# Half-column sums over edges, a reshared prologue and later background pieces in a graph-network kernel

### What does this kernel compute?

```python
xn = layernorm(x)                                   # 3125 x 256
y0, y1 = x0 @ lin1_w0 * a / 8, x1 @ lin1_w1 * a / 8   # projection of xn's parts, a: one number per node
h = silu(edge_scalars @ fc_w1 / sqrt(8)) * 1.679    # 53125 x 64
w_a, w_b, w_c, w_d = split(h @ fc_w2 / 8)           # 4 x 64 per edge
mid0 = w_a * y0[src] * ea0
mid1 = w_b * einsum('euc,ec->eu', y1[src], ea1) / sqrt(3)
mid2 = (w_c * y0[src])[:, :, None] * ea1[:, None, :]
mid3 = (w_d * ea0)[:, :, None] * y1[src]
agg  = segment_sum(concat(mid0, mid1, mid2, mid3), dst) / sqrt(20)   # edges are sorted by dst
x = x + gnn(agg) + attention(xn); x = x + experts(layernorm(x))
```

### Which lines change?

The prologue's normalised rows move from GpSimd to VectorE, all copies of projected rows to ScalarE, and the split of the edge scalars (`es_hi`, `es_in_f`) from ScalarE and VectorE to GpSimd. In `sums`, each tile's four matmuls with 128 weight columns and 96 moving columns become eight with 64 weight columns: one with 72 moving columns and seven with 24, the lower half of the weights to partitions 0 to 63 and the upper half to 64 to 127; the copy out becomes one instruction in place of two. The background pieces of the attention stand one turn later, and the inverse norms one turn behind their square roots (the same shifts stand in the TensorE and ScalarE functions, which the diff below leaves out with the plain renaming of semaphores). The block ends without a drain of GpSimd.

```diff
@@ -243,11 +243,11 @@
         HALVES = 2 * EDGE_TURNS
-        K0 = NT + 2
-        OM0 = K0 + 6
-        OM_BATCHES = ((0, 10, OM0 + 5), (10, 20, OM0 + 10), (20, NT, OM0 + 15))
-
-        block = ctx.enter_context(nc.Block())
+        K0 = NT + 3
+        OM0 = K0 + 7
+        OM_BATCHES = ((0, 9, OM0 + 5), (9, 18, OM0 + 9), (18, NT, OM0 + 13))
+
+        block = ctx.enter_context(nc.Block(no_gpsimd_drain=True))
         @block.sync
...
@@ -335,15 +332,11 @@
             nc.gpsimd.memset(zT[:, 0:4], 0.0).then_inc(S["zeroed"], 1)
-            for t in range(NT):
-                if t % TB == 0:
-                    pool.wait_ge(S["rstd_ready"], t // TB + 1)
-                if t >= 8:
-                    pool.wait_ge(S["xT_ps"], t - 7)
-                nc.gpsimd.tensor_scalar(xn[:, t % 8, :], resid[:, t, :], mv_x[:, t, 0:1], n_rstd[:, t:t + 1],
-                                        ALU.subtract, ALU.mult).then_inc(S["xn_ready"], 1)
-
+            pool.wait_ge(S["es_raw_in"], 16)
+            nc.gpsimd.tensor_copy(es_hi.bitcast(F32R), es_in_f).then_inc(S["es_split"], 1)
             pool.wait_ge(S["es_split"], 1)
+            nc.gpsimd.tensor_tensor(es_in_f.bitcast(F32R), es_in_f, es_hi, ALU.subtract).then_inc(S["es_split"], 1)
+            pool.wait_ge(S["es_split"], 2)
             for part, rows in ((es_hi, es_hl[0:8, :]), (es_in_f, es_hl[8:16, :])):
                 pool.dma_start(rows.rearrange("r e -> (r e)").rearrange("(p f) -> p f", p=P),
                                part).then_inc(S["es_stored"], 16)
...
@@ -454,11 +447,8 @@
                     root(t // TB + 1)
                 if t < NT:
                     x_transposed(t)
-                if t > 0 and (t - 1) % 2 == 0:
+                if t > 0:
                     y_evacuated(t - 1)
-                if t == 11:
-                    act.wait_ge(S["es_raw_in"], 16)
-                    A.copy(es_hi.bitcast(F32R), es_in_f).then_inc(S["es_hi_made"], 1)
             act.wait_ge(S["size_ready"], 1)
             A.activation(n_norm, n_size, ACT.Sqrt, scale=float(D)).then_inc(S["norm_ready"], 1)
             act.wait_ge(S["cols_ready"], 1)
...
@@ -468,9 +458,7 @@
                 act.wait_ge(S["sel_done"], g + 1)
                 if g >= 2:
                     act.wait_ge(S["added"], g - 1)
-                bank = ps[:, 4 + b, 0:8 * WIN].rearrange("p (q w) -> p q w", q=8)
-                A.copy(stage[0:64, b], bank[0:64, 0:4])
-                A.copy(stage[64:128, b], bank[64:128, 4:8]).then_inc(S["z_evac"], 1)
+                A.copy(stage[:, b], ps[:, 4 + b, 0:4 * WIN].rearrange("p (q w) -> p q w", q=4)).then_inc(S["z_evac"], 1)
             def silu_ops(s, n=CHUNK):
...
@@ -627,24 +609,15 @@
                 link(last)
                 V.tensor_scalar(n_var[:, tiles], mv_x[:, tiles, 1], EPS, None, ALU.add).then_inc(S["var_ready"], 1)
                 dve.wait_ge(S["std_ready"], i + 1)
-                V.reciprocal(n_rstd[:, tiles], n_std[:, tiles]).then_inc(S["rstd_ready"], 1)
-
-            statistics(0)
-            statistics(1)
-            dve.wait_ge(S["node_a_in"], 16)
-            for t in (1, 3):
-                y_evacuated(t)
-            statistics(2)
-            for t in (5, 7, 9):
-                y_evacuated(t)
-            statistics(3)
-            for t in (11, 13):
-                y_evacuated(t)
-            statistics(4)
-            dve.wait_ge(S["es_hi_made"], 1)
-            V.tensor_tensor(es_in_f.bitcast(F32R), es_in_f, es_hi, ALU.subtract).then_inc(S["es_split"], 1)
-            for t in range(15, NT, 2):
-                y_evacuated(t)
+                link(V.reciprocal(n_rstd[:, tiles], n_std[:, tiles]))
+                for t in range(i * TB, (i + 1) * TB):
+                    if t >= 8:
+                        dve.wait_ge(S["xT_ps"], t - 7)
+                    V.scalar_tensor_tensor(xn[:, t % 8, :], resid[:, t, :], mv_x[:, t, 0:1], bc(n_rstd[:, t], 1, D),
+                                           ALU.subtract, ALU.mult).then_inc(S["xn_ready"], 1)
+
+            for i in range(NODE_TURNS):
+                statistics(i)
             dve.wait_ge(S["later_in"], 16 * 14)
             dve.wait_ge(S["consts_in"], 16)
...
@@ -823,38 +796,38 @@
                     k_maximum(i - 1)
                 if i >= TB and i % TB == 0 and i // TB <= NODE_TURNS:
                     q_maximum(i // TB - 1)
-                if i > TB and i % TB == 1 and i // TB <= NODE_TURNS:
+                if i > TB and i % TB == 2 and i // TB <= NODE_TURNS:
                     q_summed(i // TB - 1)
                 if i == NT + 1:
                     k_bound()
                 if K0 <= i < K0 + 3:
                     k_shifted(2 * (i - K0))
-                if i == K0 + 3:
+                if i == K0 + 4:
                     k_valid()
-                if i == K0 + 4:
+                if i == K0 + 5:
                     context_normal()
-                if i == K0 + 5:
+                if i == K0 + 6:
                     context_turned()
-                if i == K0 + 6:
+                if i == K0 + 7:
                     mixing()
-                for b in range(3):
-                    if i == OM_BATCHES[b][2]:
-                        om_inverse(b)
             def background_2(i):
                 if i == 1:
                     raise_flag()
                 if i >= TB and i % TB == 0 and i // TB <= NODE_TURNS:
                     q_shifted(i // TB - 1)
-                if i > TB and i % TB == 1 and i // TB <= NODE_TURNS:
+                if i > TB and i % TB == 2 and i // TB <= NODE_TURNS:
                     q_normal(i // TB - 1)
                 if K0 <= i < K0 + 3:
                     k_shifted(2 * (i - K0) + 1)
                 for b in range(3):
                     first, end, turn = OM_BATCHES[b]
-                    t = first + 2 * (i - turn)
+                    per_turn = 2 if b < 2 else 4
+                    t = first + per_turn * (i - turn - 1)
+                    if i == turn + 1:
+                        om_inverse(b)
                     if first <= t < end:
-                        om_summed(t, min(t + 2, end))
+                        om_summed(t, min(t + per_turn, end))
             low_part(0)
             for i in range(EDGE_TURNS):
...
@@ -1127,13 +1094,17 @@
                 pe.wait_ge(S["prod_ready"], g + 1)
                 if g >= 2:
                     pe.wait_ge(S["z_evac"], g - 1)
-                bank = ps[:, 4 + b, 0:16 * WIN].rearrange("p (r q w) -> p r q w", r=2, q=8)
+                bank = ps[:, 4 + b, 0:4 * WIN].rearrange("p (q w) -> p q w", q=4)
+                low, high = bank[0:MUL], bank[MUL:2 * MUL]
                 for j in range(GT):
                     m = sel[:, s, b * GT + j]
-                    T.matmul(bank[:, 0, 3:7], prod[:, b, j, 0:P], m, start=(j == 0), stop=False, skip_group_check=True)
+                    part = prod[:, b, j].rearrange("p (c a u) -> p c a u", c=4, a=2)
+                    end = j == GT - 1
+                    T.matmul(low[:, 3], part[:, 0, 0, :], m[:, 0], start=(j == 0), stop=False, skip_group_check=True)
+                    T.matmul(high[:, 0:3], part[:, 0, 1, :], m[:, 1:4], start=(j == 0), stop=False, skip_group_check=True)
                     for c in range(1, 4):
-                        last = T.matmul(bank[:, :, c - 1:8:8 - c], prod[:, b, j, c * P:(c + 1) * P], bc(m[:, 0:c + 1:c], 1, 2),
-                                        start=False, stop=(j == GT - 1 and c == 3), skip_group_check=True)
+                        T.matmul(low[:, c - 1], part[:, c, 0, :], m[:, 0], start=False, stop=end, skip_group_check=True)
+                        last = T.matmul(high[:, 3], part[:, c, 1, :], m[:, c], start=False, stop=end, skip_group_check=True)
                 last.then_inc(S["sel_done"], 1)
             def qkv(t):
```

More of the change, by code:

```diff
@@ L219, in program @@
         S = {}
-        for name in """consts_in wys_in wqkv_in later_in es_raw_in es_hi_made es_split es_stored zeroed zero_in edges_in node_a_in
+        for name in """consts_in wys_in wqkv_in later_in es_raw_in es_split es_stored zeroed zero_in edges_in node_a_in
             dve_chain act_chain turn_dve turn_pe turn_act turn_pool turn_sp
-            var_ready std_ready rstd_ready size_ready norm_ready cols_ready wy_scaled prepared xn_ready xT_ps xT_sb y_ps y_act y_dve
+            var_ready std_ready size_ready norm_ready cols_ready wy_scaled prepared xn_ready xT_ps xT_sb y_ps y_sb
             resid_ready qkv_ps qkv_sb kmax_run q_sub q_exp qn_ready qT_ps qT_sb kmaxT_ps kdiag kmax_b k_sub k_exp k_masked
@@ L273, in _ @@
             for t in range(NT):
[L274 to L277, removed]
+                sp.wait_ge(S["y_sb"], t + 1)
                 sp.dma_start(y_v[:, t, :], ysb[:, t % 8, :]).then_inc(y_stored[t % 8], 16)
@@ L442, in y_evacuated @@
                     act.wait_ge(y_stored[t % 8], 16 * (t // 8))
-                A.activation(ysb[:, t % 8, :], ps[:, 2 + 5 * (t // 2 % 2), 0:256], ACT.Identity,
```

(27 more changed lines are left out.)

### What does the profiler show before the change?

One profiled execution on the slowest core, in us unless ns is written; L12 is line 12 of the kernel. 1 busy time (PEld: TensorE's weight loads), 2 busy tenths in 40 slices (PEclk: granted clock), 3 DMA queues, 4 the chain that ended last, 5 costly groups with the idle time before them and its releaser, 6 DMA issues. The chain is left out here.

```text
span 1077.8 us, 18335 instructions
## 1 busy us (share of the span) xinstructions
PE 956.7 (89%) x6037; PEld 835.0 (77%) x6037; DVE 677.9 (63%) x1776; ACT 397.5 (37%) x996; POOL 554.6 (51%) x538
## 2 busy tenths in 40 slices
PE   6738989989898989999899898999973899999995
PEld 3628989989897989999899797899963566666664
DVE  5545877778777788698689797823231144444444
ACT  1513455544555455545545543312121222222210
POOL 7944766757666667577667575401214222223331
PEclk9868989999899999999989898957555899999998
DMA  8293333333333333334334332231130333333300
GB/s 311 98 342 97 112 89 101 104 84 111 88 102 89 104 96 104 94 109 116 111 84 116 87 113 82 80 113 65 61 129 31 116 120 120 118 118 136 111 18 9
DMA packets 57061, 115.50 MB, mean 107 GB/s; under 512 B 15483, under 2 KB 35429, under 8 KB 54535
## 3 DMA queue, kind: packets, MB, share of 16 engines
q0 software_dynamic: 24528, 66.46, 20.9%
q1 hardware_dynamic: 30102, 44.33, 12.9%
q10 hardware_dynamic: 2336, 3.53, 0.9%
HBM read 95.56 MB, written 21.77 MB: 109 GB/s over the span
## 5 line engine op out<-in xcount | busy, mean ns | idle before, releaser
L358 POOL DMA_INDIRECT rows_buf<-y_dram,idx_sb x416 | 416.8, 1002 | 220.5 <-DVE rows_buf L717 113.2
L1135 PE MATMUL ps<-sel,rows_buf 128*128 128x96 f32 x2496 | 360.5, 282 | 0.0
L1135 PEld LDWEIGHTS ps<-sel,rows_buf 128*128 128x128 f32 x2496 | 325.8, 199 | 0.0
L717 DVE TENSOR_TENSOR rows_buf<-ps,rows_buf 128x384 f32<-128x384 f32 x416 | 210.3, 547 | 0.0
L1111 PE MATMUL ps<-fc_r,h_r 128*128 128x256 f32 x832 | 159.2, 315 | 29.7 <-DVE h_r L698 29.7
L1133 PE MATMUL ps<-sel,rows_buf 128*128 128x96 f32 x832 | 162.4, 278 | 7.3 <-DVE rows_buf L717 7.0
L1111 PEld LDWEIGHTS ps<-fc_r,h_r 128*128 128x128 f32 x832 | 124.1, 198 | 42.2 <-DVE h_r L698 33.0
L1133 PEld LDWEIGHTS ps<-sel,rows_buf 128*128 128x128 f32 x832 | 135.4, 197 | 14.5 <-DVE rows_buf L717 11.6
L713 DVE TENSOR_TENSOR rows_buf<-ps,rows_buf 128x256 f32<-128x256 f32 x208 | 88.0, 423 | 89.9 <-PE ps L1111 82.4
L472 ACT COPY stage<-ps 64x96 f32<-64x96 f32 x208 | 48.1, 231 | 247.8 <-PE ps L1135 247.0
L1362 PE MATMUL ps<-xT,zT 128*128 128x256 f32 (+1 forms) x512 | 111.9, 379 | 0.0
(11 more groups left out here) (184 smaller groups left out, 1109.0 us busy)
## 6 DMA issues: line engine op xcount, KB each, us to landing
rows_buf<-in_w SPq DMA_DIRECT2D x8, 1024.0 KB, 4.7
xT<-in_w SPq DMA_DIRECT2D x8, 1024.0 KB, 5.0
es_r<-es_hl SPq DMA_DIRECT2D x208, 32.0 KB
rows_buf<-y_dram,idx_sb POOLq DMA_INDIRECT x416
buf_dram<-zT SPq DMA_DIRECT2D x1, 4080.0 KB
es_hl<-kvq POOLq DMA_DIRECT2D x2, 1696.0 KB, 8.1
zT<-buf_dram SPq DMA_DIRECT2D x8, 408.0 KB, 6.2
resid<-in_x SPq DMA_DIRECT2D x5, 640.0 KB, 14.7
```

The costliest lines, as they stand in the source:

```text
L358: pool.indirect_dma_start(xg[:, g % 4, j, :], None, y_dram[:], bass.IndirectOffsetOnAxis(ap=idx_sb[:, g, j:j + 1], axis=0)).then_inc(rows_ ...
L717: last = V.tensor_tensor(prod[:, b, j, 128:512].rearrange("p (c a u) -> p c a u", c=3, a=2), bc(w[:, j, 128:256].rearrange("p (a u) -> p a ...
L1135: last = T.matmul(bank[:, :, c - 1:8:8 - c], prod[:, b, j, c * P:(c + 1) * P], bc(m[:, 0:c + 1:c], 1, 2), start=False, stop=(j == GT - 1 a ...
```

### How long did it take before?

| what | value |
|---|---|
| time, median of 3 runs | 1081.46 us (1081.2 to 1081.58) |
| profiled execution: its own time, its span | 1079.58 us, 1077.8 us |
| busy over the span: PE, PEld, DVE, ACT, POOL | 89%, 77%, 63%, 37%, 51% |
| 400 to 700 us, inside the edge loop: PE, PEld, DVE, ACT, POOL busy | 280.5, 272.6, 247.4, 144.7, 198.2 us of 300 |
| granted clock in the same stretch, and mean of the execution | 0.94, 0.892 of 2.4 GHz |
| first matmul of the edge loop | at 65.8 us |

### What happened to the run time?

New time over old: 0.9167, so faster.

| what | before | after |
|---|---|---|
| time, median | 1081.52 us (1081.2 to 1082.15, 4 runs) | 991.64 us (990.64 to 992.07, 4 runs) |
| ratio, 95% interval | | 0.9167 (0.9151 to 0.9183) |
| profiled execution: own time, span | 1079.58, 1077.8 us | 990.64, 988.8 us |
| start of the first turn of the edge loop (VectorE's one-hot operation) | 69.99 us | 56.19 us |
| from there to the start of the last of 52 turns | 618.2 us | 553.0 us |

The kernel is 90 us faster. The spans differ by 89.0 us: 13.8 before the loop, 65.2 in it, 10.0 behind it.

The account below looks back on a forecast made before the run. The prediction took TensorE, held by weight loads in the sums, to bound the edge loop. It summed 1081 - 12 - 25 - 1 = 1043 us, a few less for the copy out: 1040 us, 8 times in 10 between 960 and 1110.

Parts of the forecast that it names:

- The half-column sums: Edge loop: sixteen pairs of half as many weight columns keep a tile at about 0.86 us, giving and taking nothing; weakest term.
- The rival in which both halves work side by side: Edge loop: array halves load and multiply in parallel until VectorE bounds, some 75 us off, about 965 us; chance one in four.
- The later pieces: Edge loop: background work one turn later removes most stalls of VectorE and TensorE behind ScalarE, 25 us.
- The prologue: Before the edge loop: ScalarE paces the tiles at 21 us instead of GpSimd at 41.5 us; 12 us of the 20 counted.
- The missing drain: End of the kernel: leaving out GpSimd's closing drain saves about 1 us.
- The single copy out: Edge loop, after each tile's sums: one instruction fewer may give a few us more, 1040 us in place of 1043.
- The way to a slower kernel: Edge loop: changing shape between weights and sums, 416 times 0.17 us, costs 71 us, giving 1111 us; slower by over 0.2%: 0.34.

### Why was the prediction wrong?

Main cause: in the edge loop two parts of the change each take some 50 us off, where the prediction had 25 us for one and nothing for the other. Putting the background pieces one turn later, alone, shortened the loop from 618.2 to 570.5 us; the half-column sums, alone, to 568.2 us. They share part of it: all together reached 553.0 us. The prologue's 13.8 us and 6.5 us at the end come on top. The kernel went from 1081.5 to 991.6 us; 1040 was predicted.

- **The half-column sums were put at nothing: wrong in mechanism.** The step was that sixteen loads of half as many columns take as long as eight whole ones, 0.86 us a tile. That a load costs by its columns came out right: within one half of the array a matmul follows the last after 0.06 us, and a whole load took 0.11. What failed is the assumption that the two halves run one after the other. The trace shows 0.49 us a tile: the matmuls for the lower and the upper half of the array start 0.02 us apart, and so do their loads. When the same matmuls were ordered with the lower halves first, a group's sums rose from 1.06 to 1.37 us (1.75 before the change) and the time from 991.6 to 1011.2 us. The Trainium skill's page "TensorEngine Tiling (Array Packing)", section "Key Properties", says that tiles load and multiply in parallel; the traces agree.
- **The rival in which both halves work side by side, with a chance of one in four, was right, and its size was not.** It took 75 us off the loop, with VectorE as the next bound, and gave 965 us. The half columns took 50 us off the loop when made alone, and 17 us with all other parts in place. In those of the loop's 52 turns that ran at full clock (2.4 GHz) with and without them, they gave 29 us either way. Alone, they also gave 21 us in the other turns, among them the stalled ones, which the later pieces shorten too; with all parts in place, 12 turns ran at granted clocks of 0.67 to 0.97 and took 12 us back. Why the gain at full clock is not larger is shown in part: with half of GpSimd's gathers left out, the loop of the changed kernel fell by 30.6 us, and VectorE was busy 94% of the time from 100 to 500 us. That VectorE is then the bound is argued from this share.
- **The later pieces were put at 25 us: right in mechanism, mis-sized.** The step took most of the waits listed for VectorE and TensorE (TensorE's were 27.3 us) as the gain, and gave the slower clock behind them, which it named, no price. Nine turns carried the stalls, and with the pieces moved alone these lost 3.4 to 7.9 us each, 51.0 us together: 29.4 us of TensorE's idle time, and 21.6 us of its busy time, since these turns had run at granted clocks of 0.70 to 0.89 and now ran at 1.00. The other turns gave 3.3 us back: the whole loop shortened by 47.7 us.
- **The prologue was put at 12 us: right.** It is 13.8 us, and the loop gave none of it back: with prologue and end changed alone, its length stayed (619.6 against 618.2 us).
- **The missing drain was put at 1 us, without a row that shows it: mis-sized.** It is 6.5 us, from the last VectorE operation to the end of the span (10.0 us before, 3.5 after).
- **The single copy out was given a few us.** It was always changed together with the sums, so no run shows what it brings.
- **The way to a slower kernel did not come, and its price was half.** The change between 64 and 128 weight columns, twice in each of 208 groups, was to cost 0.17 us each time, 71 us in all. In the trace it costs about 0.08 us each time: the next matmul with 128 columns starts 0.14 us after the last of the sums, where it was 0.06 us before the change, and the sums start 0.32 us after a matmul of 512 columns, where it was 0.24. That is some 33 us of TensorE's time as an estimate (416 times 0.08 us), 0.16 us a group, where the sums of a group got 0.69 us shorter (1.75 to 1.06 us). The Trainium skill's page "TensorEngine Tiling (Array Packing)", section "Key Properties", says that a change of tiling mode drains the engine; these longer gaps agree with that, and they are its only sign here.

Open: the later pieces alone took 57 us off the median and 48 off the loop of the profiled execution. That execution was the slowest of five by 11 us, so where the rest lies is not shown; behind the loop is the likely place. What decides in which turns the clock falls stays open too.

### What carries over to other kernels?

Where weight loads bound small matmuls, look whether the result splits into halves of at most 64 partitions: alternate the halves, so that neighbours in the queue use different columns of the array. Measure a stall by the length of the turns that hold it, against turns without it: a wait of VectorE or TensorE for a piece of ScalarE in the same turn came back as 3 to 8 us on a turn of about 11, over a third of it through a lower granted clock. Two changes add up only where they gain in different turns: here the half columns brought 50 us alone and 17 us beside the later pieces. Compare turn by turn, and keep the turns at full clock apart from the others, before a gain is put down to one engine.

### What was not expected of the hardware?

- Matmuls on different halves of the array's columns start out of program order: with the lower halves first, the second tile's first lower half started at 300.56 us, before three upper halves of the first tile, the next of them at 300.61.
- With 128x64 fp32 weights a load of the sums shows 143 to 146 ns on average, against 195 to 198 ns for 128x128 before, but a new pair of halves starts every 0.06 us.
- A change between 64 and 128 weight columns cost about 0.08 us in either direction.
- With the lower halves first, three turns with a wait of TensorE of 1.24 us ran at a mean granted clock of 0.59 to 0.61 and took 16.7 to 17.3 us, and a fourth with the same wait ran at 1.00 and took 11.32 us.
- Leaving out the closing drain of GpSimd took 6.5 us off the end.
